# Moving the dense half of a graph network's first layer out of the counting stage into the second layer's stage

## Chip, core and metric

One core of one Trainium2 chip runs one launch. The metric is the device time in microseconds from the program's start to its end; below, "PE" is TensorE, "DVE" VectorE, "ACT" ScalarE, "POOL" GpSimd and "SP" SyncE.

## What is computed

100000 nodes with 128 float32 features, 25000 edges `src -> dst` sorted by `dst`, and 64 attributes an edge.

```python
h = relu(layernorm(x))                                   # 100000 x 128
def layer(h, W, b, act):                                 # W: 384 x 128
    fwd = segment_sum(h[src], dst) / max(deg_in, 1)
    bwd = segment_sum(h[dst], src) / max(deg_out, 1)
    return act(concat([h, fwd, bwd]) @ W + b)
x = x + layer(layer(h, W1, b1, relu), W2, b2, identity)
h = relu(layernorm(x))
agg = segment_sum(edge_attr, dst)
h = leaky_relu(concat([h, agg, u[0]]) @ w1 + b1)          # 256 wide
h = leaky_relu(h @ w2 + b2)
x = x + h @ w3 + b3
```

Since segment sums are linear, a neighbour's row is multiplied by W's second or third block first and scatter-added afterwards.

## The kernel before

Every engine has its own instruction stream, written out by hand, and semaphores order them. Node rows go in blocks of 512 (four rows a partition), 196 blocks; edges go in groups of 256 edges, which are 512 ends, 98 groups. `ticks` runs a loop over the 196 blocks, `sweep` one over the 98 groups. There are four stages.

*Counting stage* (semaphores `a_...`). For each block: SP loads 512 rows of x into `rows`; DVE takes their statistics (L900, L908) and centres three of the four rows a partition (L940), POOL the fourth (`centre_last`, L536); PE transposes (`dense_transposes`), ACT applies the ReLU (L677), PE multiplies by W1's first block (`dense_products`, L1209), ACT scales by the inverse deviation (L691) and SP stores the rows to `pre1` in DRAM (L339). In the same steps the degrees are counted: DVE writes two pairs of one-hot rows of the ids' digits (`onehots`, L921 and L922), PE multiplies them and accumulates a table of counts in banks 0 to 3 (`count`, L1228). POOL gathers 128 rows x[dst] a step (`pick`, L526), which SP stores in order to `xdst` (L343).

*First layer's groups* (`b_...`). For each group: POOL gathers 256 source rows (L569), SP loads the destination rows from `xdst`. DVE takes statistics (L949), ACT centres (L710), PE transposes (L1276), ACT applies the ReLU (L720), PE multiplies by W1's second and third block (`products`, L1285), ACT scales by deviation and degree (L730). The degree of each end is looked up by a product with the table (DVE `upper_digits` L985, PE `look_up` L1249, DVE `lower_digits` L993). Ends of one group with the same node are summed beforehand by a 512 x 512 equality matrix `same` (DVE L1002, PE `sums` L1297), repeated ones are sent to a dump row (`repeated`, `target`). ACT copies the sums (L744) and POOL adds them to `pre1` with four indirect accumulating DMAs of 128 rows (L584), which wait for the landing of the group before. SP also fills `node1` with blank rows (L366), 768 KB a group.

*Second layer's stage* (`c_...`). For each group: POOL gathers 512 ends' rows from `pre1` (L605); PE transposes, ACT adds the bias and applies the ReLU, PE multiplies by W2's second and third block, ACT scales by the degree (L788), DVE forms `same` from a row of keys that SP loads broadcast (`keyall`, L389 and L1097), PE sums (L1364), DVE copies (L1121), POOL adds to `node1` (L620). Between these, two node blocks a group: SP loads their rows of `pre1` and of x (L406), PE transposes, ACT applies bias and ReLU (L794), PE multiplies by W2's first block (L1383), DVE adds x (L1108), SP stores to `y1` (L418).

*MLP* (`e_...`). For each block SP loads `y1` and the summed attributes, POOL adds `node1` by an accumulating DMA (L636); then normalisation and three products in 196 steps.

The order around the change is hand-written. In the first layer's stage POOL's step is gather of group g+3, then scatter of g; in the second's, gather of g+2, then scatter of g. PE's step in the second layer is sums(g), end transposes (g+1), node transposes 0, end products (g+1), node transposes 1, node products 0 and 1.

## Time and profile before

| | |
|---|---|
| runs, median of 3 | 4330.22 us (4324.71 to 4331.82) |
| profiled execution, its own time | 4329.04 us |
| its span, first to last instruction | 4327.3 us |
| PE busy | 3656.2 us (84%) |
| DVE busy | 3060.6 us (71%) |
| ACT busy | 2117.0 us (49%) |
| POOL busy | 3250.3 us (75%) |
| bytes moved by DMA | 767.90 MB, mean 177 GB/s |

The shares are means over four stages with different limits, so they are to be read by stage: the slices of the page, and a table of busy time in windows cut at the stages' ends. What an engine waits for stands in the list of waits; where an engine neither works nor waits for another, its idle time is put down to "issue", its own instruction stream. A DMA's time is that from its issue to its landing.

### The profile page before, as it was taken

Reading aid. Unit: us, or ns where it says so; the run is one execution under the profiler, and the core shown is the slowest. Engines: PE = TensorE matmul, PEld = TensorE weight load, DVE = VectorE, ACT = ScalarE, POOL = GpSimd, SP = SyncE. Lnnn points to the kernel's source line nnn. Section 1 sums busy time; section 2 is a strip of 40 time slices with the busy share of each in tenths; the row PEclk is TensorE's granted clock in tenths of the full one; section 3 lists DMA queues with packets and bytes.
Section 4 is the critical chain, followed back from the end, with each engine's and each line's share of the span. In section 5 each row is a group of like instructions: output and inputs, shape, how many; then the busy total and the mean of one; then the engine's idle time right before and its main releaser. Section 6 shows DMA issues by size and latency. Waiting matters only on the chain.

```text
span 4327.3 us, 98317 instructions
## 1 busy us (share of the span) xinstructions
PE 3656.2 (84%) x24032; PEld 3161.5 (73%) x24032; DVE 3060.6 (71%) x10907; ACT 2117.0 (49%) x5395; POOL 3250.3 (75%) x3256
## 2 busy tenths in 40 slices
PE   7999888888888857766767676689999999999999
PEld 5666577777777746666666666578888888888888
DVE  8999888888888832222222222289999999999997
ACT  6777633333333322222222222267777777777776
POOL 6777668888888868888888888767677767776775
PEclk9999999999999978888888888899999999999999
DMA  7888766676666658888888878777777777777775
GB/s 231 261 258 259 229 153 157 152 156 158 150 158 157 153 127 204 198 205 203 198 204 199 203 198 202 190 152 154 154 156 157 154 154 156 156 156 154 156 157 119
DMA packets 860321, 767.90 MB, mean 177 GB/s; under 512 B 204931, under 2 KB 646731, under 8 KB 860283
## 3 DMA queue, kind: packets, MB, share of 16 engines
q1 hardware_dynamic: 618810, 600.36, 45.7%
q0 software_dynamic: 241472, 167.10, 29.2%
q8 instruction: 16, 0.26, 0.0%
q14 instruction: 23, 0.18, 0.0%
HBM read 406.25 MB, written 309.52 MB: 165 GB/s over the span
## 4 chain that ended last, share of the span: by engine, by line
PE 38%; DMA 10%; POOL 7%; issue 5%; DVE 2%; ACT 1%; SPq 1%; DVEq 0%; POOLq 0%; ACTq 0%
PE bank L1454 8%; DMA keyall<-keyrow 4%; PE bank L1467 4%; PE bank L1468 4%; PE bank L1469 4%; DMA ends<-pre,index 4%; POOL node L620 4%; POOL ends L605 3%; PE bank L1432 2%; PE bank L1427 2%; PE bank L1425 2%; PE bank L1426 2%; PE bank L1431 2%; PE bank L1441 2%; DMA node<-summed,rep_index 2%
## 5 line engine op out<-in xcount | busy, mean ns | idle before, releaser
L584 POOL DMA_INDIRECT pre<-summed,rep_index x392 | 620.8, 1584 | 152.7 <-issue 120.6
L620 POOL DMA_INDIRECT node<-summed,rep_index x392 | 624.2, 1592 | 130.4 <-issue 111.0
L653 POOL TENSOR_TENSOR resid<-node_out,b3s 128x128 f32<-128x128 f32 x784 | 337.3, 462 | 442.9 <-DVE rows L1188 438.6
L1138 DVE SCALAR_TENSOR_TENSOR z<-bank,bias,small 128x512 f32<-128x512 f32 x784 | 567.9, 744 | 96.8 <-ACT small L830 93.6
L830 ACT ACTIVATE small<-bank,bias_small 128x512 f32<-128x512 f32 x784 | 535.1, 683 | 136.8 <-PE bank L1469 74.4
L1097 DVE TENSOR_SCALAR same<-keyall,keys 128x512 f32<-128x512 f32 (+3 forms) x392 | 136.4, 409 | 601.0 <-DMA keyall<-keyrow 601.0
L663 POOL TENSOR_TENSOR z_lo<-z,z_hi 128x512 fp32r<-128x512 f32 x392 | 496.0, 1286 | 9.7 <-ACT z_hi L861 9.7
L776 ACT ACTIVATE endsT<-bank,b1col 128x512 f32<-128x512 f32 x98 | 67.3, 687 | 837.0 <-PE bank L1340 837.0
L605 POOL DMA_INDIRECT ends<-pre,index x392 | 380.1, 970 | 124.9 <-issue 111.0
L1249 PE MATMUL bank<-upper,table 112*128 112x256 bf16 x2744 | 340.4, 285 | 139.6 <-DVE upper L985 139.6
L1249 PEld LDWEIGHTS bank<-upper,table 112*128 112x128 bf16 x2744 | 272.4, 102 | 198.0 <-DVE upper L985 157.4
L1454 PE MATMUL bank<-w3s,z 128*128 128x128 f32 x3136 | 382.4, 275 | 3.1 <-DVE z L1138 3.1
L1454 PEld LDWEIGHTS bank<-w3s,z 128*128 128x128 f32 x3136 | 365.7, 192 | 4.1 <-DVE z L1138 4.0
L1340 PE MATMUL bank<-ident,ends 128*128 128x128 f32 x392 | 85.1, 356 | 315.7 <-DMA ends<-pre,index 315.3
L1108 DVE TENSOR_TENSOR node_out<-bank,normed 128x512 f32<-128x512 f32 x196 | 132.3, 686 | 292.5 <-PE bank L1383 290.9
L1364 PE MATMUL bank<-group_msg,same 128*128 128x192 f32 (+1 forms) x1960 | 311.5, 315 | 22.1 <-DVE summed L1121 20.2
L1467 PE MATMUL bank<-z_hi,w_hi 128*128 128x512 f32 x784 | 327.1, 417 | 0.0
L1364 PEld LDWEIGHTS bank<-group_msg,same 128*128 128x128 f32 x1960 | 301.4, 193 | 26.4 <-issue 26.4
L1468 PE MATMUL bank<-z_lo,w_hi 128*128 128x512 f32 x784 | 311.4, 397 | 0.0
L1469 PE MATMUL bank<-z_hi,w_lo 128*128 128x512 f32 x784 | 308.6, 394 | 0.0
L1340 PEld LDWEIGHTS bank<-ident,ends 128*128 128x128 f32 x392 | 56.4, 178 | 329.6 <-DMA ends<-pre,index 329.4
L1383 PE MATMUL bank<-W2s,hT 128*128 128x128 f32 x1568 | 226.9, 293 | 42.8 <-ACT hT L794 42.4
(144 smaller groups left out, 9717.1 us busy)
## 6 DMA issues: line engine op xcount, KB each, us to landing
node<-blank SPq DMA_DIRECT2D x98, 768.0 KB, 5.0
rows<-in_x_dram SPq DMA_DIRECT2D x196, 256.0 KB
pre<-node_out SPq DMA_DIRECT2D x196, 256.0 KB, 4.3
rows<-pre SPq DMA_DIRECT2D x196, 256.0 KB, 5.1
normed<-in_x_dram SPq DMA_DIRECT2D x196, 256.0 KB, 6.1
y<-node_out SPq DMA_DIRECT2D x196, 256.0 KB, 2.6
node_out<-y SPq DMA_DIRECT2D x196, 256.0 KB, 2.8
node_out<-node POOLq DMA_DIRECT2D x196, 256.0 KB, 4.9
```

The source lines that it names most:

```text
L584: pool.indirect_dma_start(pre1, bass.IndirectOffsetOnAxis(ap=rep_index[:, b, s:s + 1], axis=0), summed[:, b, s, 0:F], None, compute_op=ALU ...
L605: pool.indirect_dma_start(ends[:, b, s, :], None, pre1, bass.IndirectOffsetOnAxis(ap=index[:, b, s:s + 1], axis=0))\
L620: pool.indirect_dma_start(node1, bass.IndirectOffsetOnAxis(ap=rep_index[:, b, s:s + 1], axis=0), summed[:, b, s, :], None, compute_op=ALU. ...
L663: pool.tensor_tensor(z1_lo[:, st.b % 2, m, :], z1[:, st.b % 2, m, :], z1_hi[:, st.b % 2, m, :].bitcast(F32), ALU.subtract).then_inc(e_z1lo, 1)
L830: act.activation(small[:, m, :], bank[first_bank + m][:], ACT.Identity, scale=SLOPE, bias=bias_small[:, m:m + 1]).then_inc(ready, 1)
L1138: dve.scalar_tensor_tensor(out=z[:, m, :], in0=bank[first_bank + m][:], scalar=bias[:, m:m + 1], in1=small[:, m, :], op0=ALU.add, op1=ALU. ...
L1249: last = pe.matmul(bank[2][:, c * EG:(c + 1) * EG], table[:, c, i, r, :], upper[:, b, r, c * EG:(c + 1) * EG], start=(r + i == 0), stop=(r ...
L1364: last = pe.matmul(o, same[:, b, j, i * P:(i + 1) * P], group_msg[:, b, j, 0:w], start=(j == 0), stop=(j == i))
L1454: last = pe.matmul(bank[4][:, s * P:(s + 1) * P], z2[:, c, s * P:(s + 1) * P], w3s[:, c, :], start=(c == 0), stop=(c == HB - 1))
L1467: pe.matmul(bank[2 + m][:], w2_hi[:, c, cols], z1_hi[:, d, c, :], start=(c == 0), stop=False)
L1468: pe.matmul(bank[2 + m][:], w2_hi[:, c, cols], z1_lo[:, d, c, :], start=False, stop=False)
L1469: last = pe.matmul(bank[2 + m][:], w2_lo[:, c, cols], z1_hi[:, d, c, :], start=False, stop=(c == HB - 1))
```

## The change

The dense half of the first layer (layer norm of x, ReLU, product with W1's first block, over all 100000 rows) leaves the counting stage. DRAM's `pre1`, which held that product and then had the neighbours' sums added, becomes `sums1`, which starts at zero and holds the sums alone.

- Counting stage: only one-hots and counts remain on DVE and PE. ACT issues DMAs that fill `sums1` with zeros, 512 KB a group, and writes the pick indices (`pick` on ACT). POOL gathers two blocks of 128 destination rows a group, SP stores them. These three follow `picks`, a loop over the 98 groups with three insertions: after group 60 (`EARLY`) POOL writes the blank rows and gathers the sources of groups 0 and 1, and SP makes the first loads of the next stage; before group 76 (`LATE`) ACT waits for the counted degrees and rounds their table; before the last quad ACT prepares the first group's messages and POOL gathers the sources of group 2.
- First layer's groups: PE also multiplies the 512 ends' rows by W1's first block (bank 5), ACT scales them into `end_dense`, SP keeps them in DRAM (`end_y`). PE's sums go to one bank instead of two, and ACT copies them at once.
- Second layer: an end's pre-activation is now its row of `sums1` plus its row of `end_y`, added by DVE (`end_sums`). A node block's is made anew: SP loads x, DVE takes statistics, ACT normalises into `resid`, PE transposes, ACT applies the ReLU (`hx`), and PE accumulates W1's product and the transposed rows of `sums1` in one bank (`preactivations`). The keys for `same` are spread by a product from two digit rows (`spread_keys`), as the first layer does, instead of `keyall`'s broadcast load. SP loads two groups ahead instead of one.
- MLP: SP loads `node1` (both parts), and POOL adds `y1` to it. The first of these loads wait until all scatters and stores are done.

The core of the diff, with its empty lines left out:

```diff
@@ -54,11 +54,11 @@
...
-    pre1 = nc.dram_tensor("pre1", (NR, F), F32, kind="Internal").ap()
+    sums1 = nc.dram_tensor("sums1", (NR, F), F32, kind="Internal").ap()
     node1 = nc.dram_tensor("node1", (NR, ROW), F32, kind="Internal").ap()
     xdst = nc.dram_tensor("xdst", (G, P, 2, F), F32, kind="Internal").ap()
+    end_y = nc.dram_tensor("end_y", (G, P, 4, F), F32, kind="Internal").ap()
...
-    keyrow = nc.dram_tensor("keyrow", (G, GS), F32, kind="Internal").ap()
...
+        QUADS = G // 4
+        EARLY, LATE = 15, 19
...
+        def picks(eng, pick, early, late, last):
+            for g in range(4):
+                pick(g, g, 1)
+            with eng.Fori(1, EARLY) as q:
+                for b in range(4):
+                    pick(q * 4 + b, b, q + 1)
+            early()
+            with eng.Fori(EARLY, LATE) as q:
+                for b in range(4):
+                    pick(q * 4 + b, b, q + 1)
+            late()
+            with eng.Fori(LATE, QUADS - 1) as q:
+                for b in range(4):
+                    pick(q * 4 + b, b, q + 1)
+            last()
+            for g in range(4 * QUADS - 4, G):
+                pick(g, g % 4, g // 4 + 1)
...
+                def pick(g, b, turn):
+                    sp.wait_ge(a_pick[b], 32 * turn)
+                    sp.dma_start(xdst[bass.ds(g, 1)].rearrange("g p s f -> (g p) s f"), picked[:, b]).then_inc(a_keep[b], 16)
...
+                picks(sp, pick, first_loads, nothing, nothing)
...
+                def load_x(g, b, i):
+                    if before(g, 2):
+                        sp.wait_ge(c_out, g * 2 + i - 3)
+                    load_block(normed, x, g, b, i, c_x)
...
+                def step(g, b, uses):
+                    follows = not isinstance(g, int) or g + 2 < G
+                    if follows:
+                        for i in range(2):
+                            load_sums(g + 2, b, i)
+                        load_ends(g + 2, b)
                     for i in range(2):
...
+                        if follows:
+                            load_x(g + 2, b, i)
+                        store(g, b, uses, i)
+                        if follows and i == 0:
+                            load_attr(g + 2, b)
...
+                def pick(g, b, turn):
+                    if before(g, 4):
+                        pool.wait_ge(a_keep[b], 16 * (turn - 1))
+                    pool.wait_ge(a_index, g + 1)
+                    hold(pool)
+                    for s in range(2):
+                        pool.indirect_dma_start(picked[:, b, s, :], None, x,
+                                                bass.IndirectOffsetOnAxis(ap=pick_at[:, b, s:s + 1], axis=0)).then_inc(a_pick[b], 16)
+                def first_ends():
+                    pool.wait_ge(s_w, 16 * 11)
+                    pool.memset(blank[:, :, F:ROW], 0.0).then_inc(s_blank, 1)
+                    pool.tensor_copy(blank[:, :, 0:F], b2s[:].unsqueeze(1).to_broadcast([P, FILL // P, F])).then_inc(s_blank, 1)
+                    for g in range(2):
+                        gather_src(g, g)
+                picks(pool, pick, first_ends, nothing, lambda: gather_src(2, 0))
...
+                def dense_rows(g, b, uses):
+                    act.wait_ge(b_ymm, g + 1)
+                    if before(g, 2):
+                        act.wait_ge(b_ykept[b], 16 * (uses - 1))
+                    hold(act)
+                    for s in range(4):
+                        last = act.activation(end_dense[:, b, (s + 2) % 4, :], bank[5][:, s * P:(s + 1) * P], ACT.Copy,
+                                              scale=rstd[:, b, s:s + 1])
+                    last.then_inc(b_yrows, 1)
...
+                def pick(g, b, turn):
+                    if before(g, 4):
+                        act.wait_ge(a_pick[b], 32 * (turn - 1))
+                    act.activation(pick_at[:, b, :], keys[:, 0, 0:2, bass.ds(g, 1)].rearrange("p s g -> p (s g)"), ACT.Copy)\
+                        .then_inc(a_index, 1)
+                    fill(sums1[bass.ds(g * FILL, FILL), :], FILL // P)
...
+                    centre(0, 0, 1)
+                    centre(1, 1, 1)
+                    transposed(0, 0)
+                    messages(0, 0)
+                    dense_rows(0, 0, 1)
                 for g in range(2):
...
+                picks(act, pick, nothing, degree_table, first_group)
...
                 def step(g, b, uses):
-                    follows = not isinstance(g, int) or g + 1 < G
+                    follows, second = (not isinstance(g, int) or g + n < G for n in (1, 2))
+                    hidden(g, b, 1)
                     if follows:
+                        root(g + 1, 1 - b, 1)
+                        hidden_x(g + 1, 1 - b, 0)
                         end_rows(g + 1, 1 - b)
-                    node_rows(g, b, 0)
+                        normalised(g + 1, 1 - b, 1)
+                        end_messages(g + 1, 1 - b)
+                    if second:
+                        root(g + 2, b, 0)
                     if follows:
-                        end_messages(g + 1, 1 - b)
-                    node_rows(g, b, 1)
+                        hidden(g + 1, 1 - b, 0)
+                        hidden_x(g + 1, 1 - b, 1)
+                    if second:
+                        normalised(g + 2, b, 0)
                 for g in range(2):
                     end_index(g, g)
+                for i in range(2):
+                    root(0, 0, i)
+                    normalised(0, 0, i)
+                for i in range(2):
+                    hidden_x(0, 0, i)
+                root(1, 1, 0)
+                normalised(1, 1, 0)
                 end_rows(0, 0)
                 end_messages(0, 0)
+                hidden(0, 0, 0)
                 sweep(act, G // 2, lambda j: [step(j * 2 + b, b, j + 1) for b in range(2)])
...
+                def statistics(g, b, uses, i):
+                    n, q = g * 2 + i, 2 * b + i
+                    dve.wait_ge(c_x[q], 16 * uses)
+                    for s in range(T):
+                        last = dve.bn_stats(stats[:, q, s, :], normed[:, q, s, :])
+                    last.then_inc(c_moments, 1)
+                    dve.wait_ge(c_moments, 2 * n + 1)
+                    hold(dve)
+                    for s in range(T):
+                        last = dve.bn_aggr(moments[:, q, s, :], stats[:, q, s, :])
+                    last.then_inc(c_moments, 1)
+                def shifts(g, b, i):
+                    n, q = g * 2 + i, 2 * b + i
+                    dve.wait_ge(c_spread, n + 1)
+                    if before(g, 2):
+                        dve.wait_ge(c_normed, n - 3)
+                    dve.reciprocal(rstd[:, q, :], spread[:, q, :]).then_inc(c_rstd, 1)
+                    dve.wait_ge(c_rstd, n + 1)
...
                 def step(g, b, uses):
-                    if not isinstance(g, int) or g + 1 < G:
-                        same_as(g + 1, 1 - b, uses + b)
+                    follows, second = (not isinstance(g, int) or g + n < G for n in (1, 2))
                     if before(g, 2):
                         dve.wait_ge(c_done[b], 64 * (uses - 1))
                     dve.tensor_scalar(rep_index[:, b, :], repkey[:, :, bass.ds(g, 1)].rearrange("p s g -> p (s g)"), 0.0, None,
                                       ALU.add).then_inc(c_repindex, 1)
+                    if follows:
+                        end_sums(g + 1, 1 - b, uses + b)
+                    node_rows(g, b, uses, 0)
+                    if follows:
+                        statistics(g + 1, 1 - b, uses + b, 1)
+                        shifts(g + 1, 1 - b, 1)
                     dve.wait_ge(c_mm, g + 1)
                     for c in range(2):
                         last = dve.tensor_copy(summed[:, b, 2 * c:2 * c + 2, :],
                                                bank[6 + c][:].rearrange("p (s f) -> p s f", s=2)[:, :, 0:ROW])
                     last.then_inc(c_copied, 1)
-                    for i in range(2):
-                        node_rows(g, b, uses, i)
-                same_as(0, 0, 1)
+                    if second:
+                        statistics(g + 2, b, uses + 1, 0)
+                        shifts(g + 2, b, 0)
+                    node_rows(g, b, uses, 1)
+                    if follows:
+                        same_as(g + 1, 1 - b)
+                dve.wait_ge(b_yrows, G)
+                for i in range(2):
+                    statistics(0, 0, 1, i)
+                    shifts(0, 0, i)
+                statistics(1, 1, 1, 0)
+                shifts(1, 1, 0)
+                same_as(0, 0)
+                end_sums(0, 0, 1)
                 sweep(dve, G // 2, lambda j: [step(j * 2 + b, b, j + 1) for b in range(2)])
...
                     for s in range(4):
                         last = pe.matmul(bank[1][:, s * P:(s + 1) * P], hT[:, b, s, :], W1s[:, 1 + s // 2, :], start=True, stop=True)
                     last.then_inc(b_prod, 1)
+                    if before(g, 1):
+                        pe.wait_ge(b_yrows, g)
+                    for s in range(4):
+                        last = pe.matmul(bank[5][:, s * P:(s + 1) * P], hT[:, b, s, :], W1s[:, 0, :], start=True, stop=True)
+                    last.then_inc(b_ymm, 1)
...
+                def x_transposes(g, b, i):
+                    n, q = g * 2 + i, 2 * b + i
+                    pe.wait_ge(c_normed, n + 1)
+                    if i == 1 or before(g, 1):
+                        pe.wait_ge(c_hx, n)
                     for s in range(T):
-                        last = pe.transpose(bank[2 + i][:, s * P:(s + 1) * P], rows[:, 2 * b + i, s, :], ident[:])
-                    last.then_inc(c_T, 1)
+                        last = pe.transpose(bank[3][:, s * P:(s + 1) * P], resid[:, q, s, :], ident[:])
+                    last.then_inc(c_xT, 1)
+                def preactivations(g, b, uses, i):
+                    n, q = g * 2 + i, 2 * b + i
+                    pe.wait_ge(c_load[q], 16 * uses)
+                    pe.wait_ge(c_hx, n + 1)
+                    if i == 1 or before(g, 1):
+                        pe.wait_ge(c_hT, n)
+                    for s in range(T):
+                        o = bank[2][:, s * P:(s + 1) * P]
+                        pe.matmul(o, W1s[:, 0, :], hx[:, i, s, :], start=True, stop=False)
+                        last = pe.matmul(o, rows[:, q, s, :], ident[:], start=False, stop=True)
+                    last.then_inc(c_pre, 1)
...
                 def step(g, b, uses):
                     follows = not isinstance(g, int) or g + 1 < G
+                    ahead = (g + 1, 1 - b)
+                    node_products(g, b, 0)
+                    if follows:
+                        x_transposes(*ahead, 0)
+                        end_transposes(*ahead)
                     sums(g, b, uses)
                     if follows:
-                        end_transposes(g + 1, 1 - b, uses + b)
-                    node_transposes(g, b, uses, 0)
+                        end_products(*ahead)
+                        preactivations(*ahead, uses + b, 0)
+                        x_transposes(*ahead, 1)
+                    node_products(g, b, 1)
                     if follows:
-                        end_products(g + 1, 1 - b)
-                    node_transposes(g, b, uses, 1)
-                    for i in range(2):
-                        node_products(g, b, i)
-                end_transposes(0, 0, 1)
+                        spread_keys(*ahead, uses + b)
+                        preactivations(*ahead, uses + b, 1)
+                for i in range(2):
+                    x_transposes(0, 0, i)
+                spread_keys(0, 0, 1)
+                end_transposes(0, 0)
                 end_products(0, 0)
+                for i in range(2):
+                    preactivations(0, 0, 1, i)
                 pe.wait_ge(s_b1c, 1)
```

## Rows read from the trace of the kernel before

**Rows 1.** Stages: length; busy PE, PEld, DVE, ACT, POOL; clock; DMA share; GB/s.

```profile
17.50:515.00 497.50, 464.21 (x3122) 340.55 (x3123) 492.61 (x2745) 370.31 (x1168) 378.48 (x491) 1.00 0.87 257
515.00:552.50 37.50, 22.31 (x155) 17.74 (x154) 21.65 (x83) 12.96 (x44) 7.60 (x8) 0.77 0.53 160
552.50:1553.00 1000.50, 807.75 (x6643) 712.82 (x6641) 833.66 (x3464) 366.44 (x1247) 808.08 (x580) 0.97 0.67 149
1578.00:2811.00 1233.00, 858.28 (x5445) 798.14 (x5444) 356.20 (x871) 303.47 (x774) 991.40 (x772) 0.85 0.82 201
2821.30:4327.30 1506.00, 1491.91 (x8620) 1282.42 (x8620) 1348.32 (x3723) 1060.18 (x2155) 1042.83 (x1370) 1.00 0.71 153
```

**Rows 2.** POOL's indirect DMAs by line: ns min/median/max, first and last start.

```profile
L526 POOL DMA_INDIRECT picked<-in_x_dram,index x196: 958/974/1310, 17.6 to 510.6; - x196
L584 POOL DMA_INDIRECT pre<-summed,rep_index x392: 1552/1574/1682, 552.5 to 1551.3; - x196
L605 POOL DMA_INDIRECT ends<-pre,index x392: 940/947/1123, 1555.4 to 2783.9; - x196
L620 POOL DMA_INDIRECT node<-summed,rep_index x392: 1552/1582/1776, 1578.1 to 2810.9; - x196
```

**Rows 3.** POOL's waits, first layer's groups: total us, times, longest.

```profile
POOL pre L584 <- issue: 120.6, 373, 3.5
POOL pre L584 <- ACT summed L744: 25.8, 16, 17.6
```

**Rows 4.** Timeline, first stage: start, duration us, engine, line; 303 to 306.4 us.

```profile
303.12 0.26 DVE L921 TENSOR_SCALAR onehot_lo<-iota_lo,hilo 128x256 bf16<-128x256 f16 x1
303.31 0.31 DVE L922 TENSOR_SCALAR onehot_hi<-iota_hi,hilo 128x392 bf16<-128x392 f16 x1
303.40 0.83 PE L1228 MATMUL bank<-onehot_hi,onehot_lo 128*128 128x392 bf16 x4
303.54 0.37 DVE L908 BATCH_NORM_AGGREGATE moments<-stats 128x2 f32<-128x6 f32 x4
305.11 0.97 POOL L526 DMA_INDIRECT picked<-in_x_dram,index  x1 [2.43 <-issue]
305.55 0.56 DVE L921 TENSOR_SCALAR onehot_lo<-iota_lo,hilo 128x256 bf16<-128x256 f16 x1
```

**Rows 5.** PE's timeline: two rows of the first layer, three of the second.

```profile
1018.77 1.06 PE L1285 MATMUL bank<-W1s,hT 128*128 128x128 f32 x8
1021.18 1.48 PE L1249 MATMUL bank<-upper,table 112*128 112x256 bf16 x12 [1.36 <-DVE upper L985]
...
2101.51 0.60 PE L1374 MATMUL bank<-ident,rows 128*128 128x128 f32 x4
2107.92 3.18 PE L1364 MATMUL bank<-group_msg,same 128*128 128x192 f32 x20 [1.15 <-DVE summed L1121]
2115.81 1.12 PE L1340 MATMUL bank<-ident,ends 128*128 128x128 f32 x4 [4.71 <-DMA ends<-pre,index]
```

**Rows 6.** Groups of instructions by line: count, busy us, mean ns, idle before.

```profile
L949 DVE BATCH_NORM_STATS2 stats<-ends 128x6 f32<-128x128 f32 x392 | 85.5, 281 | 89.1 <-DMA ends<-in_x_dram,index 87.3 <-issue 1.6
L1002 DVE TENSOR_SCALAR same<-bank,keys 128x512 f32<-128x512 f32 (+3 forms) x392 | 187.4, 536 | 0.0
L1097 DVE TENSOR_SCALAR same<-keyall,keys 128x512 f32<-128x512 f32 (+3 forms) x392 | 136.4, 409 | 601.0 <-DMA keyall<-keyrow 601.0
L1108 DVE TENSOR_TENSOR node_out<-bank,normed 128x512 f32<-128x512 f32 x196 | 132.3, 686 | 292.5 <-PE bank L1383 290.9 <-issue 0.9
L844 ACT ACTIVATE normed<-node_out,shift,rstd 128x128 f32<-128x128 f32 x392 | 170.5, 485 | 0.8 <-DVE shift L1149 0.8
```

**Rows 7.** DMA issues on the page: count, KB each, median us to landing.

```profile
normed<-in_x_dram SPq DMA_DIRECT2D x196, 256.0 KB, 6.1
node_out<-y SPq DMA_DIRECT2D x196, 256.0 KB, 2.8
...
keyall<-keyrow SPq DMA_DIRECT2D x98, 256.0 KB, 5.4
```

430 lines of the change are left out of this document (177 added, 253 removed).

## Prediction

> **What bounds the kernel now.** I read the busy time by stage first, because the shares of the whole span hide the stages. There are four: counting with the first layer's dense half (17.5 to 515 us), the first layer's groups (552.5 to 1553), the second layer's stage (1578 to 2811), the MLP (2821 to 4327), with transitions between them [rows 1]. In the first, DVE is busy 492.6 of 497.5 us and PE 464: it is DVE's stage with PE close behind. In the two group stages POOL is not fully busy by the table (808 of 1000.5 us, 991 of 1233), but the rows of POOL alone show that it never rests: an indirect scatter takes 1.57 to 1.59 us and 0.30 us of "issue" stands before nearly each one [rows 2, 3]. Four scatters and two gathers are 4 x 1.88 + 2 x 1.28 = 10.1 us, and the stage gives 1000.5 / 98 = 10.21 us a group. In the second layer it is 4 x 1.88 + 4 x 1.25 = 12.5, and the scatters' first and last start give (2810.9 - 1578.1) / 98 = 12.58 us [rows 2]. Both are POOL's. The MLP is PE's (1491.9 of 1506). All else in the two group stages has room: PE 807.8 / 98 = 8.2 us a group in the first layer and 8.8 in the second, DVE 8.5 and 3.6, ACT 3.7 and 3.1 [rows 1].
>
> So the change takes work from a stage where it costs time and puts it where POOL's clockwork may hide it. It wins what the first stage loses, less what the second layer's period grows over 12.58 us.
>
> **First stage.** Removed from 196 steps: loads of x, statistics, centring, transposes, products, scaling and the store. Left: 784 one-hot operations (DVE), 784 count products (PE), 196 gathers of destination rows (POOL), and 98 fills of sums1 on ACT's DMA queue.
> - POOL: a gather takes 0.974 us [rows 2], with 0.30 before it 1.28; 98 groups x 2 = 251 us. New beside them are 6 source gathers (7.7 us) and the blank rows (1.6 us).
> - DVE: a pair of one-hots starts at 303.12 and the next operation at 303.54, so 0.42 us; 392 pairs are 165 us. One that runs into a pick took 0.56 instead of 0.26 us [rows 4]. With about 200 gathers at up to 0.30 us that is up to 60 more, so 165 to 225; nearly every pick will now meet a one-hot, and I take 220.
> - PE: four count products take 0.83 us [rows 4], so 784 of them are at most 163 us, at the full clock granted in this stage.
> - DMA: fill 512 KB, picked rows 128 KB, their store 128 KB a group. The stage moved 257 GB/s at a share of 0.87 [rows 1], so 295 at most; 768 KB are 2.6 us at that rate, level with POOL's 2.56. At most 10 us, kept in the range.
>
> The hand-written order matters more than the sums. ACT writes the pick indices and blocks on the degree table before group 76. POOL is there at about 18 + 76 x 2.56 + 7 = 220 us. The counting ends near 18 + 220 = 238 us, and copies, transposes and the rounded table take some 6 more, so POOL waits about 24 us. From 244 us 22 groups remain (56 us) and one source gather (2.6): picks end at 303. The first group's own preparation, which today fills the 37.5 us of transition [rows 1] with PE cold at 0.77, runs under these last picks. After the last pick come three DMA hops (landing, xdst store, load of group 2), about 2.8 us each by the quickest load in [rows 7], then statistics, centring and the copy (some 3.5 us) before POOL may scatter: 12 us. First scatter near **315 us instead of 552.5, a gain of 237.5 us**. The floor, with no waiting, is 18 + 251 + 9 + 12 = 290 (gain 262).
>
> The Trainium skill (SBUF — State Buffer, section Who interferes with whom) speaks against this: a DVE operation in a two-port mode and a GpSimd instruction lock each other out for the whole instruction. [rows 4] show 0.30 us lost on a one-hot beside a pick of 0.97 us, not 0.97, and a median pick no longer than the others. What the full lock would cost is the fourth rival.
>
> **First layer's groups.** Added a group: four products into bank 5 (PE), four scaled copies (ACT, L730's kind), one 256 KB store (SP); ACT's two copies of the sums become one; DVE waits for the dense rows of two groups before. PE's four products take 1.06 us and stand just before the look-up, which today waits 1.36 us for DVE's digits in such a group [rows 5]: hidden there, 1.06 us on PE at worst. PE becomes 9.3 of 10.21 us, ACT under 5. SP's store waits for rows of two groups before; behind it on SP stand the loads of the group after, which have a group's time. DMA goes from 0.67 to about 0.76. POOL's waits here sum to 25.8 us, of which 17.6 is the start [rows 3]. Cost between 0 and 1.06 x 98 = 104 us; nearest is [rows 5], so about +3.
>
> **Second layer.** Removed: keyall's broadcast load (256 KB) and 0.4 us a `same` operation read from SBUF. Added a group: `end_dense` load (256 KB, so DMA stays at 0.82); DVE: an addition of 0.69, two sets of statistics (4 x 0.28 + 0.37 + some 0.4), `same` from PSUM at 0.54 instead of 0.41; ACT: two roots, eight normalising operations of 0.49, two copies of 0.6; PE: sixteen products more, the spreading of the keys.
> - DVE: 3.6 + 0.5 + 0.7 + 3.7 = 8.5 us. ACT: 3.1 + 0.6 + 3.9 + 1.2 = 8.8 us [rows 1, 6]. Both under 12.58.
> - PE by rows at the full clock: end products 1.06, node products 2 x 1.06, preactivations 2 x 2.1, twelve transposes 3 x 0.60, sums 3.18, keys about 0.4: 12.8 us as separate batches with their drains, about 11 where batches follow each other [rows 5]. That is nearly POOL's period.
> - The new thing is a ring of waits. An x block may only be loaded when the node rows that used its buffer are out (load_x waits for c_out of two groups before), and it is needed early. Round it, with some 0.6 to 0.7 for each operation on 128x512 as in L1108 [rows 6]: load L; statistics 0.9, moments 0.5, root some 0.3, hx 0.6, end rows 0.7, end products 1.1, preactivations 2.0, transposes 0.5, node products 1.0, addition 0.7. That is L + 8.3 us, so POOL stays the bound if L is under 4.3. Today x lands 6.1 us after issue, directly behind a block of the sums issued with it; alone in the MLP's stage a block lands in 2.8 [rows 7]. After the change it is issued alone, behind three loads sent some 2 us earlier. I take L = 4.6, period 12.9: **+31 us**; bounds 12.58 (0) and 14.4 (L = 6.1; +178).
>
> **Between stages and the MLP.** The start of the second layer gains early loads and loses an addition and two preactivations before its first sums: +2. At its end node1 is loaded first and y1 added after, where today y1 already lies there: one more load, +5. The MLP itself keeps PE's 1491.9 us [rows 1]: the same bytes, only which table is loaded and which is added changes.
>
> **Sum**, against the profiled execution (span 4327.3, 4329.0 us with what lies around it): 4329.0 - 237.5 + 3 + 31 + 2 + 5 = 4132.5. The median of the runs is 1.2 us above that execution, so 4134 us.
>
> **Rivals.**
> 1. The x load rules the second layer: L = 6.1 as today, period 14.4, +178 instead of +31: 4281; with L = 5.5 it is 4222. For it: keyall, first in its burst of loads, took 5.4 us too [rows 7]. Against: 2.8 us in the MLP at a DMA share of 0.71, and a smoother issue order.
> 2. Counting is slow: PE falls to its lower level (1.2 GHz) between the one-hots, as in the transition granted 0.77 [rows 1]; 784 products at twice some 0.17 us (four in 0.83, the last one's drain left out) are 260 us, POOL stands at group 76 until 284, first scatter at 355: gain 197, 4174. Against: the gaps are parts of a microsecond, and stages where PE is busy 81% are granted 0.97.
> 3. Slower than before: PE bounds the second layer at a low clock. It is granted 0.85 there today, where it waits for gathered rows (4.71 us in [rows 5], after which four transposes take 1.12 instead of 0.60 us). If the ring above leaves PE waits that keep it at 0.7, its 11 to 12.8 us become 16 to 18, and at 17 us a group the stage grows by 433: 4536 us. It decides from 12.58 + (237.5 - 10) / 98 = 14.9 us a group, a granted clock of 0.74 to 0.86. Against: the busier PE was in a stage, the fuller the clock it was granted, in every stage of [rows 1]. The Trainium skill (TensorE: Matmul & The Clock Gate, section What's actually happening) says the same: activity releases the throttle; by that rule this rival undoes itself.
> 4. The full lock between picks and one-hots: DVE works only while POOL is between gathers or adds a whole 0.97 us to each: 196 x 0.97 + 165 = 355 us of counting, POOL held until 379, first scatter at 450: 4267.
>
> **How the numbers follow.** Forecast (4134, within 4075 to 4200) 0.60; rival 1 0.14; rival 2 0.12; rival 4 0.03; rival 3 0.07; rival 1 with a clock of 0.85, a period near 14.9, no change 0.04. Faster 0.89, same 0.04, slower 0.07; 0.2% (9 us) is about what a measurement of this kernel can tell from no change. Low end: a gain of 262, nothing added elsewhere but 5, 4072, so 4075. High end: rival 2 and most of rival 1, 4260, with under 0.2 left out.
>
> **What would show it.** First scatter near 315 us, POOL idle once for about 24 us around 220; 98 first-layer groups in 1000 to 1010 us; scatters of the second layer 12.6 to 13.2 us apart, with DVE's statistics waiting for x a little and PE granted over 0.95; x landing in 4 to 5 us. It would be wrong if PE is busy over 12.5 us a group there, if POOL waits for the copied sums in most groups, or if DVE's `lower` starts to wait for the look-up in the first layer.

## The result and the profile after

The median fell from 4330.2 to 4061.4 us (4 runs, 4055.6 to 4090.2): a ratio of 0.9395, 95% interval 0.935 to 0.944. The prediction was 4134 us, range 4075 to 4260: right in sign, 73 us too high, and the time lies below the range. The profiled execution took 4055.6 us, its span is 4054.0. Cut at the same events as before:

| part of the span, us | before | after | change | forecast |
|---|---|---|---|---|
| start to first scatter of sums | 552.5 | 296.2 | -256.3 | -237.5 |
| first to last of those scatters | 998.8 | 998.7 | -0.1 | +3 |
| to the first node scatter | 26.8 | 28.2 | +1.4 | +2 |
| first to last node scatter | 1232.8 | 1241.1 | +8.3 | +31 |
| last node scatter to the end | 1516.4 | 1489.8 | -26.6 | +5 |
| sum | 4327.3 | 4054.0 | -273.3 | -196.5 |

So 19 of the 77 us of error lie in the counting stage, 23 in the second layer, 32 in the MLP. The table of windows of the kernel after, cut as in [rows 1] (length; busy PE, PEld, DVE, ACT, POOL; clock; DMA share; GB/s), with a piece of the counting first:

```profile
100.00:150.00 50.00, 49.98 (x228) 12.83 (x226) 50.00 (x228) 4.10 (x20) 38.41 (x39) 1.00 0.82 293
296.20:1295.20 999.00, 879.62 (x7425) 792.28 (x7423) 844.36 (x3499) 465.31 (x1553) 810.05 (x580) 0.99 0.76 178
1323.10:2564.20 1241.10, 1087.19 (x8616) 1039.68 (x8614) 774.71 (x2886) 732.59 (x1923) 991.99 (x772) 0.99 0.80 198
2573.00:4054.00 1481.00, 1464.39 (x8622) 1280.71 (x8622) 1347.30 (x3724) 1059.51 (x2156) 977.54 (x1372) 1.00 0.70 156
```

In the counting both PE and DVE show as full, but PE's weight loads wait there for DVE's one-hots, once for nearly each of the 392 pairs (17 to 296 us), so the stage is DVE's:

```profile
PEld bank L1288 <- DVE onehot_hi L968: 125.7, 384, 2.3
```

In the second layer PE's busy time went from 858 to 1087 us and its granted clock from 0.85 to 0.99, and POOL's busy time stayed at 992: the chain of POOL's own gathers and scatters in [rows 2] still sets the pace. POOL's waits up to the first scatter (us in total, times, longest):

```profile
POOL picked L582 <- issue: 50.8, 163, 1.4
POOL picked L582 <- ACT pick_at L741: 15.5, 18, 10.2
POOL sums L572 <- ACT summed L728: 8.7, 1, 8.7
```

The forecast stall of 24 us on ACT's index would stand in the second row. It did not come at all: the longest piece, 10.2, is the wait before the very first pick at 16.8 us, and around group 76 (its first pick starts at 226.3) the picks follow each other at 1.25 us, with ACT rounding the table beside them at 219 to 221 us. The third row is the tail, shown again below. In the second layer, the lines of POOL, and DVE's wait for x, the ring of the prediction:

```profile
L619 POOL DMA_INDIRECT node<-summed,rep_index x392 | 623.8, 1591 | 142.5 <-issue 117.7 <-DMA node<-summed,rep_index 15.5 <-DVE summed L1190 9.3
L604 POOL DMA_INDIRECT ends<-sums,index x380 | 369.8, 973 | 115.8 <-issue 96.0 <-DMA node<-summed,rep_index 10.1 <-DVE summed L1190 9.8
DVE stats L1147 <- DMA normed<-in_x_dram: 88.3, 80, 2.9
```

DVE waits for x before 80 of some 190 blocks, but within the stage that hardly reaches POOL: of its waits for DVE's copy, the 9.3 us are one wait ahead of the stage's first scatter, and the 9.8 us before the gathers are 32 pieces of 0.3, no longer than what stands as "issue" before the others. The median period of scatters is 12.66 us in both kernels. What grew are single gaps: 14 of POOL's gaps are longer than 0.35 us (14.1 us in all beyond the usual 0.3), against 3 (6.5 us) before. The list puts 15.5 us, 9 times, to the landing of the scatters of the group before, where it has 7.4 us, 3 times, in the kernel before. That is about the +8.3; why these landings came later stays open.

### The profile page after: what moved, and what is told of

It reads as the page before. It is cut to its first block, busy times and chain, and to the rows that moved or that the text cites. A ratio compares the mean times of both kernels' runs of the same rounds, so it can differ in the third digit from the quotient of the medians.

```text
span 4054.0 us, 100111 instructions
## 1 busy us (share of the span) xinstructions
PE 3648.5 (90%) x25698; PEld 3196.7 (79%) x25698; DVE 3172.1 (78%) x11005; ACT 2298.3 (57%) x5788; POOL 3008.1 (74%) x2962
## 4 chain that ended last, share of the span: by engine, by line
PE 41%; POOL 10%; DMA 7%; issue 6%; DVE 2%; ACT 1%; SPq 1%; POOLq 0%; DVEq 0%; ACTq 0%
PE bank L1546 9%; POOL node L619 6%; PE bank L1560 4%; PE bank L1559 4%; PE bank L1561 4%; POOL ends L604 4%; DMA normed<-in_x_dram 3%; DMA node<-summed,rep_index 3%; PE bank L1524 2%; PE bank L1517 2%; PE bank L1519 2%; PE bank L1523 2%; PE bank L1518 2%; PE bank L1533 2%; PE bank L1431 2%
## 5 line engine op out<-in xcount | busy, mean ns | idle before, releaser
L572 POOL DMA_INDIRECT sums<-summed,rep_index x392 | 622.9, 1589 | 140.3 <-issue 119.9
L604 POOL DMA_INDIRECT ends<-sums,index x392 | 381.2, 972 | 121.7 <-issue 101.9
L1306 PE MATMUL bank<-upper,table 112*128 112x256 bf16 x2744 | 326.1, 278 | 85.5 <-DVE upper L1022 85.5
L1454 PE MATMUL bank<-hx,W1s 128*128 128x128 f32 x1568 | 311.7, 281 | 61.3 <-ACT hx L817 59.8
L807 ACT ACTIVATE resid<-normed,shift,rstd 128x128 f32<-128x128 f32 x784 | 321.2, 486 | 1.6 <-DVE shift L1163 1.6
L1454 PEld LDWEIGHTS bank<-hx,W1s 128*128 128x128 f32 x1568 | 239.4, 193 | 91.6 <-issue 90.5
L1455 PE MATMUL bank<-ident,rows 128*128 128x128 f32 x1568 | 305.2, 277 | 0.0
L796 ACT ACTIVATE spread<-moments,eps 128x4 f32<-128x4 f32 x196 | 58.3, 297 | 421.2 <-DVE moments L1152 414.9
L582 POOL DMA_INDIRECT picked<-in_x_dram,pick_at x196 | 197.6, 1008 | 70.8 <-issue 50.8
```

The source lines that it names most:

```text
L572: pool.indirect_dma_start(sums1, bass.IndirectOffsetOnAxis(ap=rep_index[:, b, s:s + 1], axis=0), summed[:, b, s, 0:F], None, compute_op=AL ...
L604: pool.indirect_dma_start(ends[:, b, s, :], None, sums1, bass.IndirectOffsetOnAxis(ap=index[:, b, s:s + 1], axis=0))\
L1306: last = pe.matmul(bank[2][:, c * EG:(c + 1) * EG], table[:, c, i, r, :], upper[:, b, r, c * EG:(c + 1) * EG], start=(r + i == 0), stop=(r ...
L1454: pe.matmul(o, W1s[:, 0, :], hx[:, i, s, :], start=True, stop=False)
```

## The MLP: the gain that the prediction held at nothing

The restructuring leaves the MLP's code alone but for which table is loaded and which is added. Yet its step (the distance of the last products' batches of two blocks) went from 7.593 to 7.447 us, and 196 x 0.146 = 28.6 us. There were two suspects: the tables, and the place of the MLP's tiles in SBUF. Before, the stages' tiles all started at the same byte and reused each other's room; now the counting stage's tiles (zeros, one-hots, picked rows and others) keep their own, and the later stages' tiles lie behind them. h_hi lies at byte 81920 (a multiple of 4096) of a partition before, and 33376 = 8 x 4096 + 608 bytes higher after.

**The tables.** The kernel before with the tables swapped as in the change (the wait for the last scatters moves ahead of the first loads with them):

```diff
-                sp.dma_start(node_out[:, st.b], block_of(y1, st)).then_inc(e_load[st.b], 16)
+                sp.dma_start(node_out[:, st.b], block_of(node1, st)[:, :, 0:F]).then_inc(e_load[st.b], 16)
...
-                pool.dma_start(node_out[:, st.b], block_of(node1, st)[:, :, 0:F], accum_op=ALU.add).then_inc(e_x[st.b], 16)
+                pool.dma_start(node_out[:, st.b], block_of(y1, st), accum_op=ALU.add).then_inc(e_x[st.b], 16)
```

> The kernel before with one thing of the change alone: in the MLP stage SP loads node1's rows and POOL adds y1's, instead of the other way round. In the changed kernel an MLP step takes 7.446 us instead of 7.593 (start to start of the last product's batch), 28 us over 196 steps, which the prediction had at zero. Theory of the tables: the swap makes the step shorter (POOL's 1183 ns descriptor writing for 512-byte pieces goes, or the DMA's pieces touch PE's reads less): step 7.446, total 4301 us. Theory of the addresses: PE's products read tiles that stand elsewhere in SBUF in the changed kernel; then the swap does nothing: step 7.593, total 4330 plus at most 5 for the later first load.

Measured: 4333.0 us, ratio 1.0005 (0.9994 to 1.0016), a step of 7.593. The tables do nothing for the step. They cost what was forecast for the first load: the first batch of last products starts at 2850.3 instead of 2844.8, or 38.9 us behind the last node scatter instead of 33.9.

**The place.** The kernel before with an unused tile behind `blank`, of 608 bytes a partition or of exactly the 33376 of the change, and the kernel after with 3488 bytes, which puts its tiles back on a multiple of 4096:

```diff
         blank = sb("blank", [P, FILL // P, ROW])
+        pad = sb("pad", [P, 152])
```

> The kernel before with 608 unused bytes a partition ahead of the tiles of the last three stages, which puts them as far behind a multiple of 4096 bytes as in the changed kernel, and nothing else. Theory of the addresses, in the form that the place within 4096 bytes decides: MLP step 7.446 us, total 4302 us. Theory of the tables: nothing changes, 7.593 and 4330 us.

> The kernel before with 33376 unused bytes a partition ahead of the stages' tiles, so that the MLP's tiles stand at exactly the addresses that they have in the changed kernel. Theory of the addresses in any form: MLP step 7.446 us, total 4302 us. Theory of the tables, or of anything else in the program: 7.593 and 4330 us. If this one is fast and 608 bytes are not, the whole distance decides and not the place within 4096 bytes.

> The changed kernel with 3488 unused bytes a partition ahead of the stages' tiles, which puts them back on a multiple of 4096 bytes as in the kernel before. Theory of the addresses by the place within 4096 bytes: MLP step back to 7.593 us, total 4062 + 28 = 4090 us. Theory of the tables: step stays 7.446, total 4062 us.

Measured: 4304.2 us (ratio 0.9926, 0.9899 to 0.9952), 4302.3 (0.9931, 0.9909 to 0.9954), both with a step of 7.447; and 4083.0 with 7.593. From the last node scatter to the end the profiled executions take 1489.6, 1488.7 and 1519.2 us, where the kernel before took 1516.4 and the one after 1489.8. An unused tile gives the gain to the kernel before, and takes it from the one after. That settles it: these 27 to 29 us belong to the allocation, not to the restructuring's work.

**Which tiles, and which places.** A gap of 608 bytes in the MLP's stage alone, ahead of h_hi or ahead of z1_hi:

```diff
+            own("gap", [P, 152])
             h_hi, h_lo = own("h_hi", [P, BLK], F32R), own("h_lo", [P, BLK], F32R)
...
+            own("gap", [P, 152])
             z1_hi, z1_lo = own("z1_hi", [P, 2, HB, BLK], F32R), own("z1_lo", [P, 2, HB, BLK], F32R)
```

> The kernel before with 608 unused bytes a partition in the MLP's stage alone, between attr_sums and h_hi: h_hi and all tiles behind it lie as in the run with 608 bytes behind the blank rows; attr_sums and all of the two layers' tiles stay. If the place of the MLP's tiles from h_hi on decides: a step of 7.447 us and 4302 us. If it is that of anything else (attr_sums, normed is not moved by either): 7.593 and 4330.

> The same gap between z1 and z1_hi: only z1_hi, z1_lo, small2 and z2 are moved. If the place of z1_hi and z1_lo (six of the products of a half) decides: most of the 0.146 us a step is gained. If that of h_hi, h_lo and a_parts: the products of z keep their spacing and those of h too, 7.593. If each product depends on its own operand's place: only the products of z gain, step 7.50.

Measured, one execution each: 4303.3 us and a step of 7.447; 4316.0 and 7.533. PE's groups in the MLP's steady part (busy us, mean ns of one product of 512 columns), the kernel before:

```profile
L1425 PE MATMUL bank<-h_hi,w1x_hi 128*128 128x512 f32 x386 | 152.9, 396 | 0.0
L1426 PE MATMUL bank<-h_lo,w1x_hi 128*128 128x512 f32 x386 | 153.2, 397 | 0.0
L1468 PE MATMUL bank<-z_lo,w_hi 128*128 128x512 f32 x780 | 309.8, 397 | 0.0
```

with the gap ahead of h_hi:

```profile
L1426 PE MATMUL bank<-h_hi,w1x_hi 128*128 128x512 f32 x386 | 150.3, 389 | 0.0
L1427 PE MATMUL bank<-h_lo,w1x_hi 128*128 128x512 f32 x386 | 150.2, 389 | 0.0
L1469 PE MATMUL bank<-z_lo,w_hi 128*128 128x512 f32 x780 | 304.7, 391 | 0.0
```

and with the gap ahead of z1_hi:

```profile
L1426 PE MATMUL bank<-h_hi,w1x_hi 128*128 128x512 f32 x386 | 154.0, 399 | 0.0
L1427 PE MATMUL bank<-h_lo,w1x_hi 128*128 128x512 f32 x386 | 151.7, 393 | 0.0
L1469 PE MATMUL bank<-z_lo,w_hi 128*128 128x512 f32 x780 | 304.3, 390 | 0.0
```

A step has 22 such products. They start 233.9 ns apart in the mean in the kernel before and 227.2 with the gap ahead of h_hi, and 22 x 6.7 ns = 0.147 us is the whole gain of a step. The last fence speaks against the simple answer, that each product depends on its own operand's place: h_lo was not moved by that gap, and its product went from 397 to 393 ns, h_hi's from 396 to 399. Other displacements of the kernel before, and the kernel after with 416 bytes between any two of the MLP's tiles:

> The kernel before with one unused tile of 32 bytes a partition behind the blank rows; all tiles of the later stages lie 32 bytes further. If leaving the multiple of 2048 is all that counts: a step of the MLP of 7.447 us, 4302 us in all. If a larger displacement is needed: 7.593 and 4330.

> The same with 512 bytes. If the displacement must be large: 7.447 us a step and 4302 us. If only a place that is no multiple of a power of two such as 512 counts (608 is none): 7.593 and 4330.

> The kernel before with 1312 unused bytes a partition behind the blank rows, another place for the MLP's tiles. 0, 32 and 512 bytes beyond a multiple of 4096 gave 7.593, 7.580 and 7.593 us a step, 608 gave 7.447; moving z1_hi and z1_lo alone by 608 gave 7.533. If 608 is one of many good places and the products' spacing of 227 ns is their floor: 7.447 here, or 7.58 to 7.59 if it is a bad one. If 227 ns is not the floor, a step below 7.44 could show.

> The kernel after with 416 unused bytes a partition between neighbouring tiles of the MLP's stage (h_hi, h_lo, a_pair, a_parts, small1, z1, z1_hi, z1_lo, small2), so that they no longer lie at a multiple of 2048 bytes from each other. So far the MLP's step was 7.593 us with h_hi on a multiple of 4096 bytes and 7.447 us with it 608 bytes beyond one. Theory A (only where the tiles lie against a fixed grid matters, and any place off it gives the faster step): 7.447 again, the same time within 0.2%. Theory B (tiles read and written at the same time get in each other's way when they lie at the same place of the grid): faster still, a step of 7.0 to 7.4, 10 to 90 us less in all. Theory C (each tile has its own good and bad places): between 7.447 and 7.593, up to 29 us more. The two layers unchanged.

Measured steps (one execution each, two of the last): 7.580 (32 bytes, 4327.3 us), 7.593 (512, 4331.0), 7.580 (1312, 4329.3), 7.573 (stagger, 4081.6), where h_hi lay exactly where it lies in the kernel after and its products still had 394 ns. So the place of a product's own operand is not all of it. How two tiles stand to each other, or to what else is accessed then, would be a next guess; no run here tests it, and why 608 bytes is good and 1312 is not stays open. No placement gave less than 7.447.

## Counting: 175 us instead of 220, and two rhythms

The counts ended at 193 us, not 238. The prediction charged up to 0.30 us for each one-hot beside a pick, by one row of [rows 4], 0.56 us long. The line's row in the same trace (min/median/max in ns) shows that this was the longest of all 392:

```profile
L921 DVE TENSOR_SCALAR onehot_lo<-iota_lo,hilo x392: 243/259/558, 18.6 to 512.3; 128x256 bf16<-128x256 f16 x196
```

To measure both alone, POOL waits for the end of the counting:

```diff
+                pool.wait_ge(s_count, 2 * STEPS)
                 picks(pool, pick, first_ends, nothing, lambda: gather_src(2, 0))
```

> The kernel after with one added wait: POOL's first pick waits until all of the counting products are done, so that one-hots and picks no longer run side by side. It measures both alone. Beside the picks the counting took 175 us in the kernel after (a pair of one-hots about 0.446 us), and a pick 1.015 us, or 1.404 in the stretch 45 to 182 us of the run with the late x load, against 0.95 after the counting. Theory A, the prediction's (a one-hot beside a pick loses up to 0.30 us, about 200 times, now 137): counting alone 165 us or less, picks 196 x (0.95 + 0.30) = 245 us in all; the counting's loss beside picks is then 175 - 165 = 10 us, 0.07 us a pick. Theory B (the one-hots lose nothing to the picks and are simply 0.446 us a pair): counting alone 175 again. Under both the first scatter comes near 18 + 165 to 175 + 245 + 8 + 12 = 448 to 458 us, and nothing behind it changes.

Measured: 4220.2 us, counting 168.3 us, all picks 0.952 us, first scatter at 457.9. Beside picks counting took 174.9 (first to last count), so the company of 130 gathers (126 picks and 4 source gathers start during it) costs 6.6 us, 0.05 a gather, where 55 was charged. The groups of DVE, counting alone (us busy, mean ns):

```profile
L969 DVE TENSOR_SCALAR onehot_hi<-iota_hi,hilo 128x392 bf16<-128x392 f16 x373 | 113.6, 305 | 0.0
L968 DVE TENSOR_SCALAR onehot_lo<-iota_lo,hilo 128x256 bf16<-128x256 f16 x372 | 100.1, 269 | 0.7
```

and in the kernel after, beside the picks:

```profile
L968 DVE TENSOR_SCALAR onehot_hi<-iota_hi,hilo 128x392 bf16<-128x392 f16 x380 | 124.7, 328 | 0.0
L967 DVE TENSOR_SCALAR onehot_lo<-iota_lo,hilo 128x256 bf16<-128x256 f16 x381 | 104.1, 273 | 0.8
```

The one-hots pay 4 and 23 ns. **The picks pay more, and in two ways.** In some executions they take 1.015 us, in others 1.404 for most of the counting. Picks of the kernel after, and of the kernel with the late x load (below), whose counting stage is the same code, in the same 4 us:

```profile
120.75 1.02 POOL L582 DMA_INDIRECT picked<-in_x_dram,pick_at  x1 [0.30 <-issue]
122.07 1.02 POOL L582 DMA_INDIRECT picked<-in_x_dram,pick_at  x1 [0.30 <-issue]
```

```profile
120.75 1.41 POOL L582 DMA_INDIRECT picked<-in_x_dram,pick_at  x1 [0.30 <-issue]
122.46 1.40 POOL L582 DMA_INDIRECT picked<-in_x_dram,pick_at  x1 [0.30 <-issue]
```

One every 1.32 us, which is three pairs of one-hots at 0.44, or every 1.71, four pairs at 0.43; alone it is 1.25. The execution with the slow rhythm (there from 41 to 186 us) has its first scatter 31.6 us later. The two rhythms also differ in who pays: in the slow one counting takes 169.3 us, 1.0 more than alone, and nearly all of the loss is POOL's. The kernel after itself falls into picks of 1.41 us at 180 us, for the last 10 us of its counting. One of the four runs of the result took 4090.2 us. The kernel after, repeated unchanged:

> The kernel after once more, several times, for what one execution differs from another. Of its four runs one took 4090.18 us and the others 4055.61 to 4062.02; of the two runs with the late x load the profiled one had picks of 1.404 us from 45 to 182 us instead of 1.015 and its first scatter 31 us later, and the other was 24 us shorter. Theory (picks and one-hots fall by chance into one of two rhythms): times in two clusters, near 4060 and near 4090, and the profiled one shows picks of 1.015 or of 1.404 accordingly. Rival (the 4090 was something else): one cluster, with picks of 1.015 whatever the time.

Measured: 4053.5, 4057.1, 4057.3, 4057.6, 4058.9 and 4089.8 us (ratio 0.9384, 0.936 to 0.9408; the profiled one, 4053.5, has picks of 1.016). Two clusters, as the first theory said. Of 22 executions of the kernel after and of its two variants below with other loads of group 2, five lie in the upper one. Profiled there was the slow rhythm in two other variants, the late x load and the doubled products, with a first scatter 32 and 37 us later; that the other upper times are it too is inferred.

Does the order of the one-hots set the rhythm? DVE writes both lower one-hots of a step, then both upper ones (the waits for the counts, one ahead of each pair, become one ahead of both):

```diff
-                dve.tensor_scalar(onehot_lo[:, s, :], iota_lo[:], hilo[:, 1, s, bass.ds(st.g, 1)], None, ALU.is_equal)
-                dve.tensor_scalar(onehot_hi[:, s, :], iota_hi[:], hilo[:, 0, s, bass.ds(st.g, 1)], None, ALU.is_equal)\
-                    .then_inc(s_onehot, 1)
...
+                    for i in range(2):
+                        s = st.half + 2 * i
+                        dve.tensor_scalar(onehot_lo[:, s, :], iota_lo[:], hilo[:, 1, s, bass.ds(st.g, 1)], None, ALU.is_equal)
+                    for i in range(2):
+                        s = st.half + 2 * i
+                        dve.tensor_scalar(onehot_hi[:, s, :], iota_hi[:], hilo[:, 0, s, bass.ds(st.g, 1)], None, ALU.is_equal)\
+                            .then_inc(s_onehot, 1)
```

> The kernel after with DVE writing both lower one-hots of a step and then both upper ones, instead of lower, upper, lower, upper. Picks start every 1.32 us in the quick rhythm, which is 3 pairs of one-hots at 0.44, and every 1.71 in the slow one, 4 pairs at 0.43; alone they start every 1.25. Theory (the two engines lock on the order of the two one-hots, so that POOL's pace is a whole number of pairs): another order gives another pace, for example whole numbers of 0.86 us (1.72, slow always: last pick near 315, first scatter 328 and 4090) or, with half of it, 1.29 (first scatter near 290). Rival (the pace has nothing to do with the order; a pick simply takes 1.015 or 1.404 beside any one-hots): 1.32 and 1.71 again, in about the same shares of executions. Counting 165 to 180 us under both.

Measured: five executions from 4047.8 to 4056.2 us, median 4054.6, ratio 0.9374 (0.9362 to 0.9386). Its groups in 20 to 180 us:

```profile
L582 POOL DMA_INDIRECT picked<-in_x_dram,pick_at x120 | 118.3, 986 | 36.7 <-issue 32.6 <-ACT pick_at L741 2.8 <-DMA xdst<-picked 1.2
L973 DVE TENSOR_SCALAR onehot_hi<-iota_hi,hilo 128x392 bf16<-128x392 f16 x340 | 99.2, 332 | 0.0
L970 DVE TENSOR_SCALAR onehot_lo<-iota_lo,hilo 128x256 bf16<-128x256 f16 x342 | 85.1, 299 | 2.5 <-PE bank L1287 1.1
```

In this profiled execution neither rhythm is left: picks take 0.95 to 0.99 us with no steady pace, counting takes 183.4 us instead of 174.9, and POOL, which sets the end, comes through earlier (the 151st pick starts at 219.1 us against 223.8). So the order matters, as the theory said (or the merged wait does: the edit does not tell them apart), but not in its way: neither of the paces it named, 1.72 or 1.29, came. No execution lay in the upper cluster; with 5 of 22 before, five executions in a row would miss it by chance about once in four times, so its absence is supported by the trace more than by the times.

## The order written by hand: stall and tail

The prediction took a stall at the degree table from two numbers, the counting's end and POOL's arrival at group 76. One was wrong and the stall did not come. Was the mechanism right? The table is put before group 52:

```diff
-        EARLY, LATE = 15, 19
+        EARLY, LATE = 11, 13
```

> The kernel after with EARLY, LATE = 11, 13 in place of 15, 19: ACT blocks on the degree table before group 52 instead of before group 76. The prediction had the counting end behind POOL's arrival at that group and a stall of 24 us there; the kernel after had none, since counting ended at 193 us and POOL came to group 76 later. With group 52 POOL arrives at about 17 + 52 x 2.64 = 154 us with picks of 1.015 us and at about 195 with picks of 1.404. Theory (the order written by hand works as the prediction said, only the counting was oversized): POOL stalls once from 154 until the table is copied near 200 us, 40 to 46 us, and the first scatter moves from 296 to about 335 (with fast picks until then). Rival (the stall is taken up later, by faster picks or the tail): under 20 us lost. In the case of picks of 1.404 us: no stall, first scatter near 320.

Measured: 4092.9 us, first scatter at 330.8, 34.6 later. POOL's waits to 340 us:

```profile
POOL picked L582 <- ACT pick_at L741: 47.5, 13, 33.1
```

One stall of 33.1 us, where the kernel after has none (its 10.2 is the wait before the first pick, here 9.8): the mechanism holds, the arrival decides. The stall is shorter than the 40 to 46 us expected, because that sum had POOL arrive at 154 us and left out the blank rows and source gathers after group 44, a gap of 6.8 us between picks. The last pick before the stall starts at 163.5, the next at 198.0.

The tail was forecast at 12 us (three DMA hops, then DVE's and ACT's work) and measured at 12: last pick at 284.1, first scatter at 296.2. In it POOL waits 8.7 us for ACT's first copy, which stands in ACT's order behind group 2's centring. Group 2's loads are issued before the last six groups' picks (the first part of the cut below), then, in a second try, behind the store of group 94 (the second part):

```diff
+                def third_loads():
+                    sp.wait_ge(a_keep[2], 16)
+                    loads(2, 0, 2)
+                picks(sp, pick, first_loads, nothing, third_loads)
...
+                    if isinstance(g, int) and g == G - 4:
+                        sp.wait_ge(a_keep[2], 16)
+                        loads(2, 0, 2)
```

> The kernel after with SP's loads of group 2 (destination rows, digits) issued ahead of the last six groups' picks instead of behind the last one. In the kernel after the last pick started at 284.1 us, then came two source gathers, and POOL waited 8.73 us for ACT's copy of the first sums, because ACT centres group 2 ahead of that copy and group 2's rows were loaded only at 289.8. Theory (that wait was the three DMA hops the prediction counted in its 12 us of tail): POOL's wait is gone, the first scatter comes near 288 instead of 296, 8 us less in all; first-layer groups, second layer, MLP as they were (7.447 us a step). Rival (what ACT copies is also held by something else, or SP, held at the dense rows of group 0 until 269.3 us, delays the stores of picked rows and with them POOL): under 4 us gained, or some lost.

> As the run with group 2's loads ahead of the last six groups' picks, but placed behind the store of the picked rows of group 94, where all that the loads wait for is long done. There the loads removed POOL's wait for the first sums (8.7 to 0.3 us), and gave back 3.5 us since SP, held until the dense rows of group 0 were out, stored picked rows late (POOL waited 8.8 us for stores, longest 4.2, against 4.3 us in the kernel after). Theory (both effects are what they seem): last pick near 284 again, first scatter near 288, executions with the quick rhythm at 4048 to 4053 us against 4053 to 4062 of the kernel after. Rival (the loads take DMA time from the last picks, or the first groups are then short of their loads): first scatter at 291 or later, or the 98 groups take more than 1000 us.

The first: median 4060.1 us, ratio 0.9401 (0.9374 to 0.9427). POOL's waits:

```profile
POOL picked L586 <- DMA xdst<-picked: 8.8, 16, 4.2
POOL sums L576 <- ACT summed L732: 0.3, 1, 0.3
```

The wait of 8.7 is gone, but SP, held until the dense rows of group 0 were out, stored picked rows late, and the last pick came at 287.6. The second: median 4050.7 us, ratio 0.9379 (0.9353 to 0.9404).

```profile
POOL picked L586 <- DMA xdst<-picked: 4.9, 16, 0.3
POOL sums L576 <- ACT summed L732: 1.9, 1, 1.9
```

Last pick 285.0, first scatter 290.3: 6 of the 8 us are there at that point, and in the profiled execution the second layer took 1247.9 us instead of 1241.1, which gives them back; why it did was not looked into. By the ratios neither this kernel nor the one with the other order of one-hots can be told from the kernel after (0.9384 and 0.9395 in two measurements); all beat the kernel before. Both edits in one kernel were not tried.

## Slack behind the two layers' groups

**First layer.** The four dense products are computed twice into the same bank:

```diff
-                    for s in range(4):
-                        last = pe.matmul(bank[5][:, s * P:(s + 1) * P], hT[:, b, s, :], W1s[:, 0, :], start=True, stop=True)
+                    for s in range(8):
+                        last = pe.matmul(bank[5][:, s % 4 * P:(s % 4 + 1) * P], hT[:, b, s % 4, :], W1s[:, 0, :],
+                                         start=True, stop=True)
```

> The kernel after with the four dense products of each first-layer group computed twice into the same bank (the result is the same). The prediction held the four products at +3 us in all because they stand where PE waited in some groups. Theory (POOL's period of 10.18 us covers PE, busy 879.6 of 999 us there, 8.98 a group): four more products of 1.06 us give 10.04 busy of 10.19; the stage grows by less than 30 us (10.2 to 10.5 a group). Rival (PE is already level with POOL through the chain messages, sums, copy): the stage grows by most of 98 x 1.06 = 104 us. If it grows by under 5, PE's slack is larger than its busy time says.

Measured: 4063.0 and 4090.0 us; the profiled one is in the slow rhythm, and its scatters take 996.4 us from first to last, against 998.7. The window:

```profile
330.00:1325.00 995.00, 951.84 (x8193) 876.87 (x8193) 850.85 (x3510) 473.49 (x1559) 804.33 (x577) 0.99 0.77 180
```

PE is busy 72 us more, 96% of the window, and nothing moves. The stage has room for the added products twice over; the bound of 104 us was never near.

**Second layer.** The ring of waits (load of x, statistics, products, node rows, load of x) was forecast at L + 8.3 us with L = 4.6, just over POOL's 12.58. The x load is put behind the store and the attribute loads:

```diff
-                        if follows:
-                            load_x(g + 2, b, i)
                         store(g, b, uses, i)
                         if follows and i == 0:
                             load_attr(g + 2, b)
+                        if follows:
+                            load_x(g + 2, b, i)
```

> The kernel after with one thing moved: in each step of the second layer SP issues the load of an x block behind the store of the rows (and, for the first block, behind the attribute loads, which wait for the sums of the group). In the trace of the kernel after the x load of block 0 is issued at 2006.44 us and the attribute loads at 9.65, so block 0's load comes some 4 us later, block 1's some 0.4. Ring theory (the x load closes a ring of waits of L + 8.3 us, as predicted): the mean period of 12.66 us was just above the ring, so a ring lengthened by 4 us becomes the bound, at 13.5 to 16.5 us a group: +80 to +370 us, and DVE's statistics wait for x in most groups instead of 80 blocks of 196. Slack theory (the ring was oversized and x lands with several us to spare): period 12.7 to 13.0, at most +30 us. First layer and MLP unchanged under both.

Measured: 4181.2 us (4169.1 and 4193.4), ratio 0.965 (0.9584 to 0.9717). In the profiled execution the node scatters take 1349.3 us from first to last instead of 1241.1, 13.77 a group, and the row of L1147 says:

```profile
  DMA normed<-in_x_dram: 339.9, 165
```

165 waits and 339.9 us instead of 80 and 88.3. Before the scatters POOL now waits for DVE's copy 73 times:

```profile
  DVE summed L1190: 142.3, 73
```

So the ring exists, and lengthened it rules the stage. But 4 us of delay cost 1.1 us a group. One turn of the ring in each kernel shows why: addition, load of x for two groups on, its statistics, the next group's addition. First the kernel after, then the one with the late load:

```profile
2070.86 0.69 DVE L1172 TENSOR_TENSOR node_out<-bank,normed 128x512 f32<-128x512 f32 x1 [0.42 <-PE bank L1465]
2071.58 0.33 SPq L395 DMA_DIRECT2D normed<-in_x_dram  x1
2077.28 0.87 DVE L1147 BATCH_NORM_STATS2 stats<-normed 128x6 f32<-128x128 f32 x4 [1.58 <-DMA normed<-in_x_dram]
2083.22 0.69 DVE L1172 TENSOR_TENSOR node_out<-bank,normed 128x512 f32<-128x512 f32 x1 [0.59 <-PE bank L1465]
```

```profile
2039.90 0.69 DVE L1172 TENSOR_TENSOR node_out<-bank,normed 128x512 f32<-128x512 f32 x1 [0.59 <-PE bank L1465]
2044.74 0.37 SPq L395 DMA_DIRECT2D normed<-in_x_dram  x1
2047.40 0.87 DVE L1147 BATCH_NORM_STATS2 stats<-normed 128x6 f32<-128x128 f32 x4 [2.74 <-DMA normed<-in_x_dram]
2053.25 0.69 DVE L1172 TENSOR_TENSOR node_out<-bank,normed 128x512 f32<-128x512 f32 x1 [0.41 <-PE bank L1465]
```

Over 80 groups in the middle of the stage, the mean of these three links for block 0 (end of the addition to issue of the load, issue to start of the statistics, from there to the end of the next addition) is 0.1 + 5.0 + 7.7 us in the kernel after, with statistics that wait for x in 67 of the 80 groups, and 4.2 + 2.9 + 6.7 with the late load, where they always wait. So the late load went out 4.2 us late but took 2.1 us less, and the third link gave up 1.0 us of slack: 4.2 - 2.1 - 1.0 = 1.1. At its shortest the third link takes 6.6 us, so the ring of the kernel after is about 0.1 + 5.0 + 6.6 = 11.7 us, 1 us under POOL's 12.66. Single turns with a slow load come close to the period or above it (12.4 us in the rows above), yet POOL waits for the copies inside the stage in no piece longer than 0.3 us.

## Why the prediction was off

- **Counting at 220 us: failed**, an oversized term. The 165 us of one-hots alone were nearly right (168.3 measured); the 55 us for collisions were 6.6. One row of [rows 4] with a one-hot of 0.56 us, the longest of its line, stood for 200. With 175 us there is no stall of 24 us, less some 5 us for picks 1.32 us apart instead of 1.28, and the picks end at 285 instead of 303: the 19 us. What the prediction did not see is the picks' side: 1.015 or 1.404 us instead of 0.952. Its "median pick no longer than the others" was a misreading, since [rows 2] has 974 ns for the picks and 947 for the gathers of L605.
- **Rival 2, counting at the lower clock: did not happen.** The granted clock was 1.00 from 100 to 150 us.
- **Rival 4, the full lock: did not happen**, with 175 us of counting. The Trainium skill (SBUF — State Buffer, section Who interferes with whom) lets the first comer block the other for the whole instruction; by the prediction's sum that would have been 355 us of counting. In the slow rhythm a pick gains 0.45 us, about one pair of one-hots, which would fit such a wait once per pick; that it is this lock was not shown, nor whether these one-hots run in a two-port mode.
- **Tail of 12 us: right**, by its own mechanism.
- **First layer +3: right** (-0.1): the products cost nothing there, and the doubled ones show why.
- **Second layer +31: failed**, an oversized term; the ring exists but did not bind. Of the forecast L + 8.3 = 12.9 us, L = 4.6 was about right (5.0 from issue to the statistics), and the 8.3 was too long: it charges in full, one after another, the operations that stand behind block 1's statistics (7.9 us at the least there, with a load waited for in only 4 of 80 groups), while block 0, whose load is waited for, needs 6.6. So the ring takes 11.7 us and stays under POOL's period. That period was also taken too short: 12.58 is the stretch of 97 periods and three scatters divided by 98, and the median is 12.66. The +8.3 measured are mostly waits for the landing of scatters, which the prediction did not have.
- **Rival 1, the x load rules the layer: did not happen** in the kernel after. Delayed by 4.2 us it did rule it, at 13.77 us a group.
- **Rival 3, a low clock: argued away rightly.** PE's clock rose from 0.85 to 0.99 when it got more to do.
- **Transitions: right in size** (+1.4 for +2). The +5 of the later first load was measured in the kernel before with swapped tables (+5.0, from the last node scatter to the first batch of last products); in the kernel after that stretch grew only by 1.8, and why is open.
- **MLP "keeps PE's 1491.9 us": failed**, the largest error, -28.6. The step reasoned from bytes and code, and the change had moved every tile of that stage; the runs with pads give 27 to 29 us for the move alone, in both directions. No range of the prediction contained it.

Had the MLP done as forecast, the profiled execution would have taken 4055.6 + 31.6 = 4087 us: still 45 below the 4132.5 forecast for it, but inside the range.

## What to carry to other kernels

A change that adds or drops SBUF tiles moves all the tiles behind them, and that alone can be worth 0.7% in a stage it does not touch: run the old kernel with a pad of the same size before crediting the change. A cost per collision must come from many rows, on both engines; the minimum, median and maximum of the line show whether a single row is typical. A ring of waits is sized best by delaying one link on purpose and then measuring every link again, since the delay changes the others and the list of waits also shows waits that cost nothing. Where two engines run endless short instructions side by side, look at the pace of both over a long stretch, and at several executions.

## What the runs showed of the hardware

- Products of 512 columns start 227 or some 233 to 234 ns apart in the mean in the same code at the same granted clock of 1.00 (389 to 391 or 394 to 398 ns each by the trace; 411, or 414 to 417, for z_hi with w_hi), depending on where the stage's tiles lie: 7.447 us a step with 608 bytes, 7.573 to 7.593 with 0, 32, 512, 1312 and with staggered tiles. Moving a part of the tiles gave values between.
- Indirect gathers of POOL beside one-hots of DVE fall into a pace of three or four pairs (1.32 or 1.71 us against 1.25 alone), and can stay there for 145 us. In the slow pace DVE loses 1 us in 168 and POOL 0.45 us a gather; in the quick one DVE loses 6.6 us and POOL 0.06 a gather. With another order of the same one-hots, and one wait for two, the one trace taken shows no such pace.
- A load of 256 KB of x on SP's queue took 5.0 us from its issue to the statistics that read it when it went out right behind the addition, and 2.9 us when it went out 4.2 us later.
- An indirect scatter-add of 1.59 us and the 0.30 us before each indirect DMA did not change with what was added beside them here: POOL's median period stayed at 10.2 and 12.66 us with PE's busy time up by 9, 27 and (doubled products) 18%.
